# Three-pass projections, merged head-value products, two row buffers per lane and a new step order in a four-layer graph attention kernel

**Profile.** One profiled execution on the slowest core, in us unless ns is written; L12 is line 12 of the kernel. 1 busy time (PEld: TensorE's weight loads), 2 busy tenths in 40 slices (PEclk: granted clock), 3 DMA queues, 4 the chain that ended last, 5 costly groups with the idle time before them and its releaser, 6 DMA issues.

```text
span 2919.3 us, 56959 instructions
## 1 busy us (share of the span) xinstructions
PE 2774.3 (95%) x20224; PEld 2484.4 (85%) x20224; DVE 2316.9 (79%) x8110; ACT 2267.7 (78%) x6023; POOL 966.1 (33%) x1231
## 2 busy tenths in 40 slices
PE   4899999999999999999999999999999999999996
PEld 4788888888888888888888888888888888888884
DVE  4778878878878878878778778788788788788774
ACT  3678778778787787787787787787787787787783
POOL 2233333333333333333333333333333333333322
PEclk9999999999999999999999999999999999999998
DMA  3000000000000000000000000000000000000000
GB/s 105 4 12 16 8 16 16 8 16 16 8 16 16 9 16 16 8 15 16 8 16 16 9 15 16 8 16 16 8 16 16 9 15 16 9 16 8 5 9 11
DMA packets 24587, 43.23 MB, mean 15 GB/s; under 512 B 3696, under 2 KB 6512, under 8 KB 24304
## 3 DMA queue, kind: packets, MB, share of 16 engines
q1 hardware_dynamic: 24304, 39.60, 4.4%
HBM read 22.81 MB, written 16.78 MB: 14 GB/s over the span
## 4 chain that ended last, share of the span: by engine, by line
PE 92%; DVE 6%; ACT 1%; issue 1%; POOL 0%; DMA 0%; POOLq 0%; SPq 0%; DVEq 0%
PE banks L790 15%; PE banks L797 14%; PE banks L803 14%; PE banks L798 13%; PE banks L842 12%; PE banks L815 11%; PE banks L1010 4%; PE banks L989 4%; DVE probs L742 3%; PE banks L854 2%; PE banks L1021 1%; PE banks L874 1%; DVE probs_t L564 1%; DVE norm L656 0%; ACT probs L525 0%
## 5 line engine op out<-in xcount | busy, mean ns | idle before, releaser
L375 POOL TENSOR_TENSOR var_eps<-mean_var,eps 128x2 f32<-128x2 f32 x256 | 55.6, 217 | 1025.3 <-DVE mean_var L645 1025.2
L790 PE MATMUL banks<-h_buf,probs_t 128*128 128x256 f32 x1536 | 377.7, 382 | 0.7 <-ACT probs_t L477 0.7
L815 PE MATMUL banks<-ident,probs 128*128 128x128 f32 x2048 | 307.2, 278 | 11.1 <-DVE probs L700 7.7
L790 PEld LDWEIGHTS banks<-h_buf,probs_t 128*128 128x128 f32 x1536 | 277.2, 193 | 30.0 <-ACT probs_t L477 1.4
L506 ACT ACTIVATE h_full_high<-banks 128x256 fp32r<-128x256 f32 x256 | 98.0, 383 | 253.6 <-PE banks L803 253.5
L797 PE MATMUL banks<-w_full_high,hid_high 128*128 128x258 f32 (+1 forms) x1024 | 282.2, 307 | 8.4 <-DVE w_full_low L584 7.8
L815 PEld LDWEIGHTS banks<-ident,probs 128*128 128x128 f32 x2048 | 234.3, 141 | 44.9 <-issue 15.6
L691 DVE SCALAR_TENSOR_TENSOR probs<-probs 128x256 f32<-128x256 f32 x512 | 262.4, 546 | 5.7 <-ACT probs L465 0.7
L387 POOL TENSOR_TENSOR x_cur<-x_cur,probs 128x256 f32<-128x256 f32 x128 | 91.3, 733 | 530.7 <-DVE probs L723 530.5
L471 ACT ACTIVATE probs<-probs,shift 128x256 f32<-128x256 f32 x512 | 256.6, 510 | 13.3 <-DVE probs L691 13.3
L798 PE MATMUL banks<-w_full_low,hid_high 128*128 128x258 f32 (+1 forms) x1024 | 258.2, 283 | 0.0
(11 more groups left out here) (151 smaller groups left out, 9269.6 us busy)
## 6 DMA issues: line engine op xcount, KB each, us to landing
x_in<-in_x_dram SPq DMA_DIRECT2D x64, 256.0 KB, 3.0
out_dram<-y_out SPq DMA_DIRECT2D x64, 256.0 KB, 3.2
probs_t<-in_L_gnn_mlp_w_dram SPq DMA_DIRECT2D x2, 512.0 KB, 7.5
probs<-in_L_gnn_W_fc_dram SPq DMA_DIRECT2D x1, 1024.0 KB, 8.8
w_gat<-in_L_gnn_W_dram SPq DMA_DIRECT2D x2, 256.0 KB, 5.3
probs_t<-in_L_gnn_a_dram SPq DMA_DIRECT2D x2, 256.0 KB, 6.9
hid_t<-in_L_gnn_a_fc_dram SPq DMA_DIRECT2D x1, 512.0 KB, 9.1
probs<-in_adj_dram SPq DMA_DIRECT2D x1, 256.0 KB, 3.3
```

The source lines that it names most:

```text
L790: mm = pe.matmul(out, a, b, start=(k == 0), stop=(k == len(lhs) - 1))
L815: tr = pe.transpose(bank[:, b * 2 * P + a * P:b * 2 * P + (a + 1) * P], src[:, a, b * P:(b + 1) * P], ident[:, :])
```

**Timings so far.**

- time, median of 3 runs: 2919.81 us (2919.52 to 2920.84)
- the profiled execution's own time: 2921.27 us
- its span in the profile: 2919.3 us
- mean granted TensorE clock: 0.991
- TensorE matmul busy: 2774.3 us (95%), 20224 instructions
- TensorE weight load busy: 2484.4 us (85%)
- VectorE busy: 2316.9 us (79%)
- ScalarE busy: 2267.7 us (78%)
- GpSimd busy: 966.1 us (33%)
- chain that ended last: PE 92%, DVE 6%, ACT 1%, issue 1%

**Reference program.**

```python
h = relu(layernorm(x)); x = x + gat0(h, adj)      # h W0, masked softmax over neighbours, att @ hW0, relu
h = relu(layernorm(x)); x = x + gnn1(h, adj)      # up to 512 (relu), full gat on 512, elu, + residual,
                                                  # down to 256 (relu), masked gat with W_hand, elu, elu, + residual, relu
h = relu(layernorm(x)); x = x + gat2(h, adj)      # h W2, masked softmax, att @ hW2, elu
h = relu(layernorm(x)); x = x + heads(h, adj)     # 4 heads of 64: q, k, v, masked softmax, att @ v, Wo, layernorm
```

**Change tried.**

- `project` goes from fp32 to three fp32r passes; its weights get high and low parts, staged through `y_out`. `norm_low` is now made for all four layers, and the hand projection gets `down_high` (a second ScalarE eviction of each half) and `down_low` (half on GpSimd, half on VectorE).
- For the first and third gat the node tile 1 is projected first, then tile 0.
- The two `mix_heads` steps of TensorE become one, behind all four transposed heads.
- `x_in` and `x_cur` become `x_bufs`, eight buffers, two per lane that take turns; rows are updated in place, and a load is issued behind the store of the sample eight before it.
- `norm` and `inv_t` lose their own buffer: `norm` lies in the last head of `probs`, `inv_t` in `hid_t`. The first normalisation of a sample waits for the transposes of the lane's heads 2 and 3 instead of `att_t_ready`; the first `turn` now waits for `att_t_ready`.
- All values of `STARTS` are new, `PERIOD` is not.

```diff
 def turn_parts(i):
-    return [(PE, "turn", i), (ACT_E, "turn", i)] + [(DVE, "norm_low", i)] * (i in (1, 3))
+    return [(PE, "turn", i), (ACT_E, "turn", i), (DVE, "norm_low", i)]
...
-       (PE, "down", 0), (PE, "down", 1), (ACT_E, "down", 0), (ACT_E, "down", 1)]
+       (PE, "down", 0), (PE, "down", 1), (ACT_E, "down", 0), (POOL, "down_low", 0), (ACT_E, "down", 1), (DVE, "down_low", 0)]
...
-       (PE, "mix_heads", 0), (PE, "turn_inv", 0), (ACT_E, "turn_inv", 0), (PE, "mix_heads", 1), (DVE, "mix_heads", 0),
+       (PE, "turn_inv", 0), (ACT_E, "turn_inv", 0), (PE, "mix_heads", 0), (DVE, "mix_heads", 0),
...
-        w_gat = [sb(f"w_gat{g}", [P, KT, F + 2]) for g in range(3)]
+        w_gat = [parts_of(f"w_gat{g}", [P, KT, F + 2]) for g in range(3)]
...
-        x_in = lanes("x_in", [P, T, F])
-        x_cur = lanes("x_cur", [P, T, F])
+        x_bufs = lanes("x_even", [P, T, F]) + lanes("x_odd", [P, T, F])
...
+        norm = [b[:, HEADS - 1, :, :] for b in probs]
+        inv_t = [b[:, 0:KT, :] for b in hid_t]
...
+        def tile_order(g):
+            return (0, 1) if g == 1 else (1, 0)
+        def x_of(n):
+            return x_bufs[(n - 1) % (2 * LANES)]
...
             def down(f, s, n, before):
                 act.wait_ge(down_mm, nth(n, 2, 1 + f))
-                act.activation(low_t[s][:, f, :], banks[s][f][:, 0:NODES], ACT.Relu, bias=b_down[:, f:f + 1])\
-                    .then_inc(low_t_ready, 1)
+                for out in (low_t, down_high):
+                    act.activation(out[s][:, f, :], banks[s][f][:, 0:NODES], ACT.Relu, bias=b_down[:, f:f + 1])\
+                        .then_inc(low_t_ready, 1)
...
             def normalise(l, s, n, before):
...
                 if l == 0 and before is not None:
-                    dve.wait_ge(att_t_ready, before)
+                    dve.wait_ge(head_turned[1], nth(before, 2, 2))
...
             def turn(l, s, n, before):
+                if l == 0 and before is not None:
+                    pe.wait_ge(att_t_ready, before)
...
             def project(g, s, n, before):
-                src = low_t[s] if g == 1 else norm_t[s]
+                parts = (down_high[s], down_low[s]) if g == 1 else (norm_high[s], norm_low[s])
...
-                for t in range(T):
+                if g != 1:
+                    pe.wait_ge(norm_t_ready[g], n)
+                late = [False, False]
+
+                def highs(t):
                     for k in range(KT):
-                        if t == 0:
-                            if g == 1:
-                                pe.wait_ge(low_t_ready, nth(n, 2, 1 + k))
-                            elif k == 0:
-                                pe.wait_ge(norm_t_ready[g], n)
-                        mm = pe.matmul(banks[s][t][:, 0:F + 2], src[:, k, tile(t)], w_gat[g][:, k, :],
-                                       start=(k == 0), stop=(k == KT - 1))
-                    mm.then_inc(h_mm[g], 1)
+                        if g == 1 and not late[k]:
+                            pe.wait_ge(low_t_ready, nth(n, 4, 2 + 2 * k))
+                            late[k] = True
+                        by_high(banks[s][t][:, 0:F + 2], [of_both(parts, ALL, k, tile(t))], [of_both(w_gat[g], ALL, k, ALL)],
+                                "lhs", first=(k == 0))
+
+                def lows(t):
+                    by_low(banks[s][t][:, 0:F + 2], [of_both(parts, ALL, k, tile(t)) for k in range(KT)],
+                           [of_both(w_gat[g], ALL, k, ALL) for k in range(KT)], "lhs").then_inc(h_mm[g], 1)
+
+                if g == 1:
+                    highs(0)
+                    highs(1)
+                    pe.wait_ge(down_low_first, n)
+                    pe.wait_ge(down_low_second, n)
+                    lows(0)
+                else:
+                    highs(1)
+                    pe.wait_ge(norm_low_ready[g], n)
+                    lows(1)
+                    highs(0)
+                lows(g == 1)
...
-            def mix_heads(i, s, n, before):
-
-                if i == 0:
-                    pe.wait_ge(head_t_ready[0], nth(n, 2, 2))
-                    pe.wait_ge(head_t_ready[1], nth(n, 2, 1))
-                else:
-                    pe.wait_ge(head_t_ready[1], nth(n, 2, 2))
-                for u in range(T):
-                    for r in range(2):
-                        h = 2 * i + r
...
+            def mix_heads(_, s, n, before):
+
+                pe.wait_ge(head_t_ready[0], nth(n, 2, 2))
+                pe.wait_ge(head_t_ready[1], nth(n, 2, 2))
+                for i in range(HEADS // 2):
+                    for u in range(T):
+                        for r in range(2):
+                            h = 2 * i + r
```

More of the change, by code:

```diff
@@ L208, in bass_graph_layers @@
         hid_low = over("hid_low", [P, HT, NODES], "probs", 2 * TILE)
+        down_high, down_low = over("down_high", [P, KT, NODES], "hid_t"), over("down_low", [P, KT, NODES], "hid_t", TILE)
         q_high, q_low = over("q_high", [P, KT, NODES], "hid_t"), over("q_low", [P, KT, NODES], "hid_t", TILE)
         k_high, k_low = over("k_high", [P, KT, NODES], "h_buf", TILE), over("k_low", [P, KT, NODES], "low_t")
-        inv_t, att_t = norm, low_t
+        norm = [b[:, HEADS - 1, :, :] for b in probs]
+        inv_t = [b[:, 0:KT, :] for b in hid_t]
+        att_t = low_t
         inv_wide = [b[:, :, :].rearrange("p k n -> p (k n)").rearrange("p (t h d) -> p t h d", t=T, h=HEADS)
@@ L218, in wide_of @@
             return buf[:, :, :, :].rearrange("p h t n -> p (h t n)")
+        stage_gat = [y_out[g][:, :, :] for g in range(3)]
         stage_full = wide_of(probs[3])[:, 0:HT * H].rearrange("p (k f) -> p k f", k=HT)
@@ L234, in bass_graph_layers @@
             "s_const", "s_masks", "s_folds", "s_high", "s_low"))
-        x_loaded, y_stored = sems("x_loaded", LANES), sems("y_stored", LANES)
+        x_loaded, y_stored = sems("x_loaded", 2 * LANES), sems("y_stored", LANES)
         stats_made, var_ready, rstd_ready, normed = (
@@ L238, in bass_graph_layers @@
         turned, norm_t_ready = sems("turned", 4), sems("norm_t_ready", 4)
-        norm_low_ready = {1: sem("norm_low_ready1"), 3: sem("norm_low_ready3")}
+        norm_low_ready = sems("norm_low_ready", 4)
         h_mm, h_ready = sems("h_mm", 3), sems("h_ready", 3)
@@ L254, in bass_graph_layers @@
         full_mixed, full_exp, full_elu, full_sum = (sem(n) for n in ("full_mixed", "full_exp", "full_elu", "full_sum"))
-        down_mm, low_t_ready = sem("down_mm"), sem("low_t_ready")
+        down_mm, low_t_ready, down_low_first, down_low_second = (
+            sem(n) for n in ("down_mm", "low_t_ready", "down_low_first", "down_low_second"))
         qk_mm, qk_high_ready = sems("qk_mm", 2), sems("qk_high_ready", 2)
@@ L283, in bass_graph_layers @@
         WEIGHTS = {
-            "first": [(setup_adj, adj.rearrange("(p t) j -> p t j", t=T)), (w_gat[0][:, :, 0:F], rows(W0)),
+            "first": [(setup_adj, adj.rearrange("(p t) j -> p t j", t=T)), (stage_gat[0], rows(W0)),
                       halves_of(a0, 0)],
@@ L288, in bass_graph_layers @@
             "down": [(stage_down, rows(mlp2_w)), (b_down[:, :], column(mlp2_b))],
-            "gats": [(w_gat[1][:, :, 0:F], rows(W_hand)), halves_of(a_hand, 1), (w_gat[2][:, :, 0:F], rows(W2)),
+            "gats": [(stage_gat[1], rows(W_hand)), halves_of(a_hand, 1), (stage_gat[2], rows(W2)),
                      halves_of(a2, 2)],
@@ L302, in bass_graph_layers @@
         ALL3 = (slice(None),) * 3
-        SPLITS = {"up": [(w_up, ALL3, stage_up)], "full": [(w_full, (slice(None), slice(None), slice(2, H + 2)), stage_full)],
+        FIRST_F = (slice(None), slice(None), slice(0, F))
+        SPLITS = {"first": [(w_gat[0], FIRST_F, stage_gat[0])], "up": [(w_up, ALL3, stage_up)], "full": [(w_full, (slice(None), slice(None), slice(2, H + 2)), stage_full)],
                   "down": [(w_down, ALL3, stage_down)],
+                  "gats": [(w_gat[g], FIRST_F, stage_gat[g]) for g in (1, 2)],
                   "heads": [(w, ALL3, stage) for w, stage in zip((w_q, w_k, w_v), stage_qkv)]}
@@ L308, in bass_graph_layers @@
         CONSTANTS = 5
-        FOLDS = {"first": 2 * KT, "full": 2 * KT + 2 * HT + 2, "gats": 6 * KT + 2 * HT + 2}
+        FOLDS = {"first": 2 * KT + 2, "full": 2 * KT + 2 * HT + 4, "gats": 6 * KT + 2 * HT + 8}
+        def tile_order(g):
+            return (0, 1) if g == 1 else (1, 0)
+        def x_of(n):
+            return x_bufs[(n - 1) % (2 * LANES)]
         def run(engine, steps, setup):
@@ L329, in _, with load @@
         def _(sp):
-            sp.dma_start(x_in[0][:, :, :], x_d[0]).then_inc(x_loaded[0], 16)
+            def load(n):
+                sp.dma_start(x_of(n)[:, :, :], x_d[n - 1]).then_inc(x_loaded[(n - 1) % (2 * LANES)], 16)
+            load(1)
             with nc.allow_non_contiguous_dma(reason="four bias vectors, once"):
@@ L335, in _ @@
                     if 0 < g < LANES:
[L336 to L345, removed]
```

(102 more changed lines are left out.)

6 lines of the change are left out of this document (3 added, 3 removed), and 22 rows, old and new, of the table STARTS.

**After the run.** Slower: a run takes 1.6% more time than it did.

The changed kernel takes 2967.61 us, median of four runs (2967.35 to 2968.32), against 2920.32 us for the kernel before in the same comparison: 1.0162 times as long, 95% interval 1.0145 to 1.018. That is 47.3 us slower; the forecast was 2839 us, 2790 to 2900.

The account below looks back on a forecast made before the run. The prediction took TensorE's walk through its fixed order as the bound: 2919.8 - 60 (projections) - 73 (old wait) + 45 (new waits) + 7 (splitting first weights) = about 2839 us, range 2790 to 2900.

Parts of the forecast that it names:

- TensorE's order: Steady part: TensorE, busy 42.85 of 44 us, sets the end by how fast it walks its fixed order.
- Three fp32r passes in place of one fp32 product: Projections on TensorE: 1.44 us instead of 1.75, saving 0.31 us three times a sample, about 60 us.
- The old wait ahead of the second scores step: TensorE's idle time for VectorE's maxima, 1.15 us a sample, 73.3 us in all, mostly covered by the new order.
- The new waits: TensorE waits where the new order is tight: 0.7 us a sample, 45 us added.
- the full attention's softmax: Tight place: only one product, a turn and one projection of TensorE work to hide behind; no size of its own.
- the hand projection, soon after its two evictions: Tight place on TensorE: the projection follows closely on ScalarE's two evictions; no size of its own.
- VectorE's and ScalarE's busy sums: Per sample, VectorE 35.90 to about 37.7 us, ScalarE 35.28 to 36.3, both still below TensorE.
- splitting the first weights: At the kernel's start, splitting the first weights adds 7 us.
- The forecast's way to be slower: TensorE waits over 2.5 us more a sample for softmax and low parts, 160 us, ending near 2950 us; slower 0.09.
- The added work of VectorE: Beside TensorE's path, per sample: two low-part subtractions of 684 ns and about 0.4 us more.
- ScalarE's added evictions: Beside TensorE's path: two evictions of 500 ns a sample on ScalarE.

**Why the prediction was wrong.**

The main cause of the measured outcome is that small VectorE operations with all operands in SBUF were held while GpSimd ran, in the stretch of VectorE that the new order had made decisive: a scaling of two numbers a partition that takes 0.16 us by itself took about 1 us and ended 0.03 us after GpSimd's operation. The holds come to 3.48 us a sample, of which VectorE's timeline shows none as a wait. Taking two meetings away, with all work left in, brought the time from 2967.6 to 2817.0 us: moving GpSimd's output step into a stretch where VectorE reads PSUM or makes statistics gave 107.5 us (2860.1 us), and making one normalisation ahead of GpSimd's addition gave 43 us more (here the new place in VectorE's order may have a part).

Point by point:

- The forecast took TensorE's order as what sets the end, and it did before the change (chain 92% TensorE). That was right for before. After, TensorE's own work is 41.36 us of a 44.62 us sample, and the rest is waiting for VectorE.
- Three fp32r passes in place of one fp32 product were put at 0.31 us saved, three times a sample, 60 us. The direction was right and the size too large: the three projections took 1.75, 1.74 and 1.85 us before and take 1.65, 1.67 and 1.53 us after, 0.49 us a sample, 31 us. The forecast read 1.44 us for twelve passes from a stretch that followed other fp32r passes. Here each projection follows other work, the second pass comes 0.20 to 0.31 us after the first and not 0.12 us, and one projection waits a little for its low part. The merged head-value step went from 2.03 to 1.87 us. All of TensorE's work together got 1.17 us shorter, 75 us, so this side of the sum held; where the remaining half microsecond lies was not followed.
- The old wait ahead of the second scores step was to go, for 73 us. It went: 73.3 us of idle time for the maxima became 4.0. From start to start it had cost 1.44 us a sample, 92 us.
- The new waits were put at 0.7 us a sample, 45 us. This is the step that failed: they cost 3.26 us a sample, 209 us. Of the places named beforehand the full attention's softmax cost 0.80 us, near the whole sum put down; the hand projection, soon after its two evictions, shows no wait. The other 2.46 us, 157 us, stand behind holds, the 0.87 us for a low part (`hid_low`) among them. The price was read off VectorE's and ScalarE's busy sums, which left room (37.7 of 44 us; VectorE's measured 39.88), and off operation times measured in the old order. In the new order the median of the scaling of the head scores' maxima (`shift`) went from 170 to 934 ns, since three of four stand beside a GpSimd operation of 1.3 us.
- With these figures the sum closes: 2920 - 75 - 92 + 209 + 5 = 2967 us. The 7 us put down for splitting the first weights were not measured alone; outside the steady part the changed kernel is 5 us longer.
- The forecast's way to be slower, over 2.5 us a sample more of waits for softmax and low parts and an end near 2950 us, had a chance of 0.09. It was near in size and half right in kind. Its sum only gives 2950 us if the 160 us stand in place of the 45 us already put down and not on top of them. What it lacked was the reason that made it likely.
- The added work of VectorE is a smaller part: leaving out its three new low parts brought 45 us back (2922.7 us), 0.7 us a sample for 1.8 us of work. Part of that is holds as well: without the low parts `shift` took 521 ns on average and not 763. How much the work costs by itself stays open. What ScalarE's added evictions cost in this order was not tried by itself; in the order of before, with the new work put in by hand, the hand projection waited for them and the kernel took 3050.4 us. That kernel is 83 us slower than the changed one, so the new order as a whole is not the fault; the meetings of VectorE and GpSimd in it are.

The warning stood in the trace of before. There GpSimd's output step also meets VectorE: a leaky relu whose two operations take 0.75 us elsewhere takes 1.84 us beside it. VectorE, then GpSimd, of the kernel before:

```profile
1409.69 1.84 DVE L691 SCALAR_TENSOR_TENSOR probs<-probs 128x256 f32<-128x256 f32 x2
```

```profile
1409.63 1.28 POOL L409 TENSOR_TENSOR y_out<-y_out,x_cur 128x512 f32<-128x512 f32 x1
```

It cost little there: TensorE had 6 us of other work between that softmax's spread row and its transposes, and those started about 0.15 us late.

**What to carry to other kernels.**

When a change reorders steps, lay VectorE's timeline beside GpSimd's and look for operations far longer than the shortest of their kind: in these traces a hold counts as busy time, so neither VectorE's waits nor its share of busy time names it. Price a step in its new neighbourhood, not by its mean in the old one, and put GpSimd's long operations beside VectorE work that was not held here: operations with one operand in PSUM, and statistics. An engine with spare time over the whole round can still set the end in one stretch of it.

**What was unexpected of the hardware.**

- An operation of VectorE on two numbers a partition, 0.16 us by itself, took up to 1.20 us beside a GpSimd operation on 128x512, and ended 0.02 to 0.03 us after it. Larger held operations end later: the normalisation of 128x256 0.15 us after GpSimd's, the leaky relu of 128x256 0.28 us.
- Not every operation on SBUF is held. Statistics of SBUF rows (0.74 us for two), reciprocals (0.15 and 0.16 us beside a `hid_low` of 1.29 us) and operations with one operand in PSUM (0.41 us for a maximum of the head scores) kept their times beside GpSimd operations on 128x512. The Trainium skill, page "SBUF — State Buffer", section "Who interferes with whom", says that a VectorE instruction with at most one SBUF input, outside the modes that use both ports, does not contend; these rows agree.
- Behind transposes the first fp32r pass starts 0.20 us ahead of the second, behind fp32 products 0.23 to 0.31 us, where later passes follow each other by 0.12 us.
